# First normalisation's rows on ScalarE instead of VectorE, with a bias row from GpSimd

### What does this kernel compute?

```python
def _layernorm(x, axis=-1, eps=1e-05):
    m = jnp.mean(x, axis=axis, keepdims=True)
    v = jnp.var(x, axis=axis, keepdims=True)
    return (x - m) / jnp.sqrt(v + eps)
...
    h = _L0_tok_ref(x, L0_tok_W_main, ...)
    h = jnp.concatenate([h, txt], axis=1)
    h = h + _L0_attn_ref(_layernorm(h, axis=-1), L0_attn_Wq, L0_attn_Wkv, L0_attn_Wo, L0_attn_bo)
    h = h + _L0_ffn_ref(_layernorm(h, axis=-1), L0_ffn_gate_w, ...)
    return h
```

### What was edited?

The row (x - mean) * rs becomes x * rs + shift with shift = -mean * rs. VectorE stores the negated mean, GpSimd multiplies it by rs once for each octet, and ScalarE makes the row, between its copies of mx2 and q, where VectorE made it ahead of the maximum.

```diff
-        mean1 = sb("mean1", [128, B])
+        mean1, shift1 = sb("mean1", [128, B]), sb("shift1", [128, B])
...
 def first_pow(o):  # GpSimd
                 nc.gpsimd.tensor_tensor(rs1[0:T, o * OCT:(o + 1) * OCT], ve1[0:T, o * OCT:(o + 1) * OCT], half[0:T, :],
                                         ALU.pow).then_inc(S["rs1_done"], 1)
+                after(pool, "mean1_done", o)
+                after(pool, "rs1_done", o)
+                nc.gpsimd.tensor_tensor(shift1[0:T, o * OCT:(o + 1) * OCT], mean1[0:T, o * OCT:(o + 1) * OCT],
+                                        rs1[0:T, o * OCT:(o + 1) * OCT], ALU.mult).then_inc(S["shift1_done"], 1)
...
 def step(o, k):  # ScalarE
                     nc.scalar.activation(mx2[k % 2][0:T, :, :], mx[k % 2][0:T, :].unsqueeze(2).to_broadcast([T, H, 2]),
                                          ACT.Copy).then_inc(S["mx2_done"], 1)
+                if ok(n + 8):
+                    if k == 0:
+                        after(act, "shift1_done", o + 1)
+                    after(act, "xt_done", n + 8, -1)
+                    nc.scalar.activation(xn[k % 2][0:T, :], h[0:T, n + 8, :], ACT.Identity, bias=shift1[0:T, n + 8:n + 9],
+                                         scale=rs1[0:T, n + 8:n + 9]).then_inc(S["xn_ready"], 1)
...
 def first_stats(o, i):  # VectorE
-                nc.vector.tensor_copy(mean1[0:T, bass.ds(o * OCT, OCT)], mv1[0:T, :, 0]).then_inc(S["mean1_done"], 1)
+                nc.vector.tensor_scalar(mean1[0:T, bass.ds(o * OCT, OCT)], mv1[0:T, :, 0], -1.0, None, ALU.mult).then_inc(S["mean1_done"], 1)
...
 def step(o, k):  # VectorE
-                if ok(n + 8):
-                    if k == 0:
-                        after(dve, "mean1_done", o + 1)
-                        after(dve, "rs1_done", o + 1)
-                    after(dve, "xt_done", n + 8, -1)
-                    nc.vector.tensor_scalar(xn[i][0:T, :], row(n + 8), mean1[0:T, bass.ds(n + 8, 1)], rs1[0:T, bass.ds(n + 8, 1)],
-                                            ALU.subtract, ALU.mult).then_inc(S["xn_ready"], 1)
```

More of the change, by code:

```diff
@@ L237, in build @@
             "z_done zs_copied zsum_done zm_copied tok_done tok_stat tok_mv tok_ve tok_rs tok_g tok_mul tok_norm "
-            "st1_raw st1_done mean1_done ve1_done rs1_done xn_ready xt_done xt_copied qa_done qb_done q_copied k_copied "
+            "shift1_done st1_raw st1_done mean1_done ve1_done rs1_done xn_ready xt_done xt_copied qa_done qb_done q_copied k_copied "
             "v_done v1_done vr_done v_ready "
```

### What does the profiler show before the change?

The page is one execution under the profiler, slowest core; times in us unless marked ns, Lnnn a source line. Parts: engine busy times, 40 slices in busy tenths (PEclk is TensorE's granted clock), DMA queues, the critical chain, the costliest instruction groups (busy, mean ns, idle before and its releaser), DMA issues.

```text
span 946.2 us, 19944 instructions
## 1 busy us (share of the span) xinstructions
PE 690.0 (73%) x6114; PEld 570.3 (60%) x6114; DVE 597.7 (63%) x2016; ACT 438.6 (46%) x1044; POOL 545.8 (58%) x692
## 2 busy tenths in 40 slices
PE   4827999898988989989997667677676766667200
PEld 3615888787777878777776436556565655556200
DVE  1685899798888989879898424434443434344343
ACT  1544887787777868768785102222222222212000
POOL 3362125767668676667767742565556566545454
PEclk9967999999999999999998579787878788788755
DMA  8810000100001000000101126454544555564497
GB/s 273 221 34 8 2 2 26 32 28 29 27 31 34 26 31 27 29 25 29 37 26 37 41 81 177 140 147 138 152 136 144 156 151 147 160 178 129 114 316 197
DMA packets 68684, 87.92 MB, mean 93 GB/s; under 512 B 13980, under 2 KB 61216, under 8 KB 68426
## 3 DMA queue, kind: packets, MB, share of 16 engines
q1 hardware_dynamic: 31508, 34.09, 13.6%
q10 hardware_dynamic: 24976, 29.25, 10.6%
q0 software_dynamic: 12096, 23.30, 7.4%
HBM read 57.23 MB, written 30.87 MB: 93 GB/s over the span
## 4 chain that ended last, share of the span: by engine, by line
PE 36%; issue 18%; DVE 16%; another core or an unknown queue 5%; POOL 5%; SPq 5%; DMA 4%; ACT 3%; DVEq 0%; ACTq 0%; POOLq 0%
PE bank L840 6%; PE bank L652 5%; DMA x2t<-expert_rows 4%; PE bank L849 4%; PE bank L739 3%; PE bank L786 3%; PE bank L699 2%; SPq L406 2%; DVE mx L1219 2%; PE bank L753 2%; PE bank L826 2%; POOL dispatched L579 2%; SPq L410 2%; DVE o L1254 2%
## 5 line engine op out<-in xcount | busy, mean ns | idle before, releaser
L592 POOL DMA_INDIRECT expert_rows<-yb,dst_i x186 | 181.8, 977 | 145.5 <-DVE yb L1339 93.7
L579 POOL DMA_INDIRECT dispatched<-pay,sloti x192 | 205.7, 1071 | 56.0 <-issue 54.2
L1329 DVE TENSOR_TENSOR hide<-bank,sge 128x256 f32<-128x256 f32 x93 | 39.5, 424 | 136.1 <-ACT sge L1004 86.6
L999 ACT ACTIVATE xe<-bank 128x256 f32<-128x256 f32 x93 | 35.6, 383 | 167.2 <-PE bank L826 58.6
L840 PE MATMUL bank<-xe,kt 128*128 128x256 f32 (+1 forms) x296 | 80.6, 409 | 41.0 <-issue 39.9
L652 PE MATMUL bank<-xt,wqkv 128*128 128x452 f32 x384 | 102.5, 399 | 1.1 <-DVE xt L1238 0.7
L840 PEld LDWEIGHTS bank<-xe,kt 128*128 128x128 f32 x296 | 55.3, 226 | 50.5 <-issue 44.7
L549 POOL TENSOR_SCALAR ve<-mv 113x1 f32<-113x1 f32 x64 | 14.8, 231 | 107.3 <-DVE mv L1244 106.8
L652 PEld LDWEIGHTS bank<-xt,wqkv 128*128 128x128 f32 x384 | 70.0, 199 | 6.6 <-DVE xt L1238 0.9
L1219 DVE TENSOR_REDUCE mx<-s 113x8 bf16<-113x904 bf16 x64 | 69.6, 1088 | 5.3 <-ACT s L967 5.0
L786 PE MATMUL bank<-kt,qt 64*113 64x113 f32 x1024 | 68.9, 270 | 1.3 <-DVE h L1231 0.6
(11 more groups left out here) (187 smaller groups left out, 1832.7 us busy)
## 6 DMA issues: line engine op xcount, KB each, us to landing
kt<-in_w_ffn ACTq DMA_DIRECT2D x74, 192.0 KB
xs_all<-dispatched SPq DMA_DIRECT2D x77, 140.0 KB
x2t<-expert_rows SPq DMA_DIRECT2D x16, 672.0 KB
vr<-in_w_ffn ACTq DMA_DIRECT2D x35, 192.0 KB
out_h<-h ACTq DMA_DIRECT2D x16, 224.0 KB
x2t<-in_x ACTq DMA_DIRECT2D x4, 864.0 KB, 7.3
x2t<-in_x SPq DMA_DIRECT2D x4, 864.0 KB, 9.5
dispatched<-pay,sloti POOLq DMA_INDIRECT x192
```

The costliest lines, as they stand in the source:

```text
L579: pool.indirect_dma_start(out=xs_dram[:, :], out_offset=bass.IndirectOffsetOnAxis(ap=sloti[:, q % (PAYS // GRP), b % GRP, c:c + 1], axis=0 ...
L592: pool.indirect_dma_start(out=y_dram[:, :], out_offset=bass.IndirectOffsetOnAxis(ap=dst_i[:, slot, j:j + 1], axis=0), in_=yb[slot % RW][:, ...
```

### How fast was the old version?

| what | value |
|---|---|
| time, median of 3 runs | 951.0 us (944.67 to 951.02) |
| profiled execution: time, span | 948.0 us, 946.2 us |
| busy over the span: TensorE, VectorE, ScalarE, GpSimd | 690.0, 597.7, 438.6, 545.8 us |
| busy from 300 to 480 us, of 180: the same four | 162.9, 158.3, 135.8, 122.6 us |
| granted TensorE clock from 300 to 480 us, mean of the whole execution | 0.99, 0.87 |
| the row's operation on VectorE (L1214), x64 | 342 ns median |
| ScalarE's copy of xt (L948) | 0.27 us |

### Did it help?

Change in run time: +0.52%.

The changed kernel took 950.8 us (median of 42 runs), the kernel before, run beside it, 946.3 us (42 runs). The ratio is 1.0052, with a 95% interval from 1.0035 to 1.0068: slower by half a per cent, about 5 us, where 3 us less was forecast. The profiled execution of the changed kernel has a span of 949.9 us against 946.2 us.

What follows compares the result with a forecast made beforehand. TensorE was taken as close to the bound in the attention stage, 162.9 of 180 us busy, VectorE following. About 1 us from the loop and 2 us at the start came off 951 us, giving 948 us, between 938 and 960.

Steps and rivals of the forecast that it cites:

- The steady loop gains about 1 us: Attention stage's steady loop: about 5 us saved on VectorE against 4 us lost on ScalarE, so about 1 us gained.
- The gain from VectorE: Steady loop: roughly 20 steps bound by VectorE each save the row's 0.26 us, about 5 us.
- The cost on ScalarE: Steady loop, ahead of the q copy: steps where TensorE waits for q get about 0.25 us longer, 4 us.
- 16 steps: Steady loop: steps delayed at the q copy, the 11 recorded waits plus some with little slack, 4 us.
- The gain at the start: Ahead of the loop: rows no longer queue on VectorE behind the last two octets' statistics, about 2 us.
- The strongest way to the other side: Loop: ScalarE's pt, mx, row, q chain ends last; 56 steps 0.2 us longer, 11 us, about 960 us; no own chance.

Runs made afterwards that it cites:

- the load alone: Kernel before, VectorE keeping its row, plus a second, unread row on ScalarE ahead of the q copy; 953.4 us against 945.4 us, ratio 1.0072.
- the relief alone: Changed kernel with ScalarE making only the first octet's rows, the other 56 transposes taking stale buffers; 942.2 us against 945.4 us, ratio 0.9967.

### Why was the prediction wrong?

The main cause of the measured 5 us is the place of ScalarE's new activation. It stood between the mx copy and the q copy, TensorE's v product waits for that q copy, and VectorE's relief gave nothing back that the traces show. With VectorE keeping its row and ScalarE only making a second, unread one in that place, the stretch from the first to the last of the 64 maxima (the loop) took 432.2 us, against 422.8 us before and 432.4 us in the changed kernel. With VectorE relieved and ScalarE's row unread, the loop took 434.1 us with the row ahead of the q copy and 420.8 us with it one instruction further on, behind that copy. (These two kernels leave out the normalised rows of items 8 to 63.)

- **"The steady loop gains about 1 us" is the step that failed**, with both of its terms, 5 us gained on VectorE and 4 us lost on ScalarE. The loop lost 9.6 us.
- **The gain from VectorE, forecast as 5 us, was nothing.** With the row off VectorE and not made elsewhere, the loop took 423.5 us, 0.7 us more than before. (That kernel leaves out the normalised rows of items 8 to 63, so what follows works on other values; the granted clock was 0.99 as before.) The forecast took TensorE's waits for VectorE, 18.5 us, and gave 0.26 us of each of some 20 back. But the row stood directly ahead of the maximum, and there other things soon ended last: the scores that ScalarE copies, the second norm's reciprocal deviation from GpSimd, TensorE's products. VectorE's busy time fell by 9.4 us in 360 us, four of its waits rose by 6.9 us, and TensorE's waits for o and xt stayed at 18.1 us. What a wait costs says nothing about whether removing work half to two thirds of a step earlier reaches it (a row at 308.40, the xt operation at 311.74 and the o operation at 313.00).
- **The cost on ScalarE was mis-sized, 4 us forecast and 9.3 us measured**, in price and in number. The price was taken from the xt copy, 0.27 us, of similar size, and put at 0.2 to 0.3 us. The row lasts 0.48 us and takes 0.38 to 0.39 us of ScalarE's time from its start to the next one. The xt copy has no operand per partition and reads another memory, PSUM; the row has a scale and a bias per partition. A nearer row was in the trace before: the patch stage's 72x128 activation with a scale per partition, 390 ns mean over 32. The Trainium skill, ScalarE: Activation LUTs, section "What ACT_TABLE_LOAD costs", gives 186 ns plus 0.833 ns per column with immediates and about 93 ns more for each pointer operand. By that page the row is estimated at 186 + 107 + 2 x 93 = 479 ns, and the trace agrees: 484 ns median over 64.
- **The number: 16 steps were forecast, 41 waited.** The forecast took the 11 recorded waits for q as the steps in which q ended last, and added a few. But by the timeline of the kernel before, the v product began 0.05 us after the end of the q copy in 40 of the 54 steps between 120 and 500 us. In most of these the profile lists no wait of the product, since the transpose just ahead kept TensorE busy until about then, as here, where the q copy ends at 303.86:

```profile
303.33 0.53 ACT L940 ACTIVATE qt<-bank 128x452 f32<-128x452 f32 x1
...
303.56 0.28 PE L747 MATMUL bank<-ident,xn 113*128 113x113 f32 x1
...
303.92 0.94 PE L753 MATMUL bank<-wqkv,xt 128*113 128x512 f32 x3
```

In the changed kernel it was 50 of 54 steps. With the load alone the v product waited 22.9 us in 41 steps, where it had waited 6.6 us in 11. Not all of these 16.3 us reach the loop, which lost 9.3: TensorE's waits for xt and o, which come behind, fell from 18.5 to 11.6 us, and that for the x2t copy from 6.8 to 4.7 us.
- **The gain at the start was right in kind, 2 us forecast and 1.9 to 2.9 us measured.** From the first transpose to the first maximum it was 19.1 us before and 18.0 us with the load alone, both with the rows on VectorE, and 16.1 us in the changed kernel. The rows no longer queue behind two octets' statistics, and the 1.1 us wait at the transpose went.
- **The strongest way to the other side, named at 960 us, was the way it went**: ScalarE's chain of copies pt and mx, the row and the q copy ending last in nearly every step. It was given 11 us in the loop, and 9.6 us came. 951 + 9.6 - 2.9 gives 958 us from the base that the forecast used, within its range; the measured difference is smaller, 5 us, as the two stretches by traces sum to 6.7 us and single executions scatter by more than the rest.
- **That 950.8 us lies near the forecast 948 us is luck.** The forecast started from 951.0 us, the median of 3 runs, where 42 runs give 946.3 us. From that base its 3 us less would be 943 us, and the gain at the start covered a part of the loop's loss.

Three rivals are out. That the loss is the row coming late for TensorE's transpose, which the changed kernel shows as its largest new wait, 11.4 us: with the transposes not waiting for it, the load kept and VectorE relieved, the loop took 434.1 us. That ScalarE's total load counts: with the same row for one item ahead made behind the v copy, where ScalarE had waited for TensorE, the loop took 423.3 us and the kernel 942.3 us against 945.4 us. That the granted clock differed: it was 0.98 in the changed kernel against 0.99 before, from 120 to 480 us, but with the load alone it was 1.00 and 0.99 and the loop was as long.

It stays open why the relief finds no use in any of the steps. One stop in each octet, in which VectorE and ScalarE wait for a releaser that the profile calls remote, may take in a part of it: VectorE's five such waits ahead of its reciprocals for o, between 120 and 500 us, sum to 5.3 us before and to 6.2 us with the relief alone. No run took this stop away.

### What carries over to other kernels?

Idle time of an engine in a pipelined loop belongs to places, not to the engine: ScalarE was idle a quarter of the time, and one activation cost 9 us in one place, nothing behind the next instruction and nothing where the engine waited anyway. Before work is moved, look at the first wait of a consumer behind the place it goes to, and put it behind the instruction that feeds that wait. Here that was measured with a row that nobody read; TensorE transposes the real row ahead of the v product, so the place that worked with the real row was one step ahead, behind the v copy (942.3 us against 945.4 us). For the engine that is relieved, ask what ends last at the very next instruction; and price an instruction by a row with the same kinds of operands, not only the same shape.

### What did the runs show that was not expected?

- One place in ScalarE's list, ahead of or behind a copy of 0.53 us, was worth 13.3 us of 434.1 us over 56 steps, in one trace of each kernel, 0.24 us per step.
- A wait of 11.4 us for one producer vanished without any gain, since a second producer on the same engine finished 0.4 us behind it. The name on a wait tells who came last, not who must be made faster.
- The same row of 113x128 takes 342 ns on VectorE and 484 ns on ScalarE, both median over 64.
